# Second layer's gate/up products and down projection joined into one program per engine, with three down-weight chunks prepared ahead

## What was changed

The blocks of `layer1_stage` and `down1_stage` become one: each stage returns its five engine programs, and one block runs them one behind the other on each engine. Where the barrier stood, single semaphores now guard the reuse of banks and buffers (`factor_free`, `hi_home`, `lo_home`, `bank_free`, `hidden`, `down_factor_read`).

- The down factors are loaded at the start of layer 1, into the last two chunks of `hidden1`, and split in five parts, one every 16 steps from step 32 on.
- The first four down-weight chunks are loaded into the raw weight buffer as its halves come free in the last steps.
- In the last 16 product steps (160 to 175) the three factor matmuls, combines and splits of down chunks 0 to 2 and the splits of hidden chunks 0 and 1 are done.
- From then on the factor matmuls run three chunks ahead (two before), in the middle of a chunk.
- The accumulators get other banks; the low parts of the down weights are stored in reverse order, behind 36352 unused bytes per partition.

The diff, cut to its core:

```diff
@@ Up.pe_product
             if b == 1 and not more:
                 pe.wait_ge(self.u if k == 0 else self.h, 2 * o)
+                pe.wait_ge(*self.down_factor_read[k])
@@ class Down
+    AHEAD = 3
...
     def pe_chunk(self, pe, b, o):
...
-        if b == 0 and o + 2 < self.n:
-            self.pe_factor(pe, o + 2)
         pe.wait_ge(self.hlo, k + 1)
         if b == 0:
             pe.wait_ge(self.wlo, o + 1)
         for i in range(NJ):
+            t = NJ * b + i
+            if o == 0 and t in self.bank_free:
+                pe.wait_ge(*self.bank_free[t])
+            if b == 0 and i == 2 and o + self.AHEAD < self.n:
+                self.pe_factor(pe, o + self.AHEAD)
...
+class Down1(Down):
+    def low(self, o):
+        return self.w_lo[:, self.n - 1 - o, :]
+
+    def raw_slot(self, o):
+        return self.w_raw[:, (o + 2) % 4, :]
...
+    def factor_bank(self, o):
+        return self.bank[(2, 7, 0)[o] if o < 3 else 6 * (o % 2)]
...
+LRD1_PARTS = [slice(CH1 * P, CH1 * P + D)] + [slice(352 * n, 352 * (n + 1)) for n in range(4)]
+LRD1_HI_AT, LRD1_LO_AT = {32 + 16 * n: n for n in range(5)}, {34 + 16 * n: n for n in range(5)}
+DOWN1_FACTOR, DOWN1_COMBINE = {161: 0, 164: 1, 173: 2}, {162: 0, 165: 1, 174: 2}
+DOWN1_HI, DOWN1_LO = {163: 0, 166: 1, 175: 2}, {163: 0, 166: 1, 175: 2}
+HIDDEN1_HI, HIDDEN1_LO = {168: 0, 170: 1}, {169: 0, 171: 1}
@@ layer1_stage
-        lrd_raw = up.w_raw[0:96].rearrange("p a k c m -> p (a k c m)")[:, 0:CH1 * P + D]
+        lrd_raw = e.hid1[0:96, CH1 - 2:CH1, :].rearrange("p o t -> p (o t)")[:, 0:CH1 * P + D]
...
+        def sync(sp):
+            sp.dma_start(lr_raw[:, FIRST:], d["lr1"][:, FIRST:]).then_inc(lr_in, 16)
+            sp.dma_start(lrd_raw, d["lrd1"]).then_inc(lrd_in, 16)
+            for o in range(2, CH1):
+                up.sp_load(sp, o)
+            for o in range(4):
+                if o % 2 == 0:
+                    sp.wait_ge(up.eff[1], CH1 - 1 + o // 2)
+                e.down1.sp_load(sp, o)
...
+        stage.before_down = dict(
+            hidden=up.h, factor_free={0: (up.u, 2 * CH1 - 3), 1: (up.h, 2 * CH1 - 3), 2: (up.u, 2 * CH1 - 1), 3: (acc_s, len(units))},
+            hi_home={0: (up.wlo, 2 * CH1), 3: (up.mm, 4 * CH1)}, lo_home={8: (pv_mm, NJ * len(units))},
+            bank_free={0: (th_s, NJ * len(units) - 1), 1: (th_s, NJ * len(units)), 2: (up.h, 2 * CH1 - 1), 3: (rows_s, len(units)),
+                       4: (up.u, 2 * CH1), 5: (up.h, 2 * CH1)},
+            added=(acc_s, len(units)))
@@ down1_stage
+        down = e.down1 = Down1(nc, ctx, "down1", CH1, (ALU.mult, 2.0, ALU.add), e.bank, d["w_down1"], e.lrd1, e.hid1, True,
+                               e.down1_raw, None, (3, 4, 1, 5, 2, 7, 0, 6), 36352 // 4)
...
@@ build
+                layer1 = layer1_stage(nc, e, d, to_down1)
+                down1 = down1_stage(nc, e, d, out, layer1)
+                with nc.Block() as block:
...
+                    @block.tensor
+                    def _(pe):
+                        layer1.tensor(pe)
+                        down1.tensor(pe)
```

More of the change, by code:

```diff
@@ L296, with __init__ @@
 class Down:
-    def __init__(self, nc, ctx, tag, n, combine, bank, w_dram, lr, hid, ends, early, small=None):
+    AHEAD = 3
+    def __init__(self, nc, ctx, tag, n, combine, bank, w_dram, lr, hid, ends, early, small, acc, between=0):
         sb = lambda nm, s, d=F32: ctx.enter_context(nc.sbuf_tensor(f"{tag}_{nm}", s, d))
@@ L300, in __init__ @@
         self.n, self.combine, self.bank, self.w_dram, self.lr, self.hid = n, combine, bank, w_dram, lr, hid
-        self.ends = ends
+        self.ends, self.acc_banks = ends, acc
         self.w_raw, self.raw = early
@@ L304, in __init__ @@
         self.w_hi = sb("w_hi", [P, n, D], F32R)
+        if between:
+            sb("between", [P, between])
         self.w_lo = sb("w_lo", [P, n, D], F32R)
@@ L315, in acc, with raw_in @@
     def acc(self, t):
-        return self.bank[t]
-    def factor_bank(self, o):
-        return self.bank[4 + o % 2]
+        return self.bank[self.acc_banks[t]]
+    def low(self, o):
+        return self.w_lo[:, o, :]
+    def raw_slot(self, o):
+        return self.w_raw[:, o % 4, :]
+    def raw_in(self, o):
+        return self.raw[o % 4], 16 * (o // 4 + 1)
     def sp_load(self, sp, o):
[L323 to L326, removed]
+        if o >= 4:
+            sp.wait_ge(self.eff, o - 3)
+        sp.dma_start(self.raw_slot(o), self.w_dram[o * P:(o + 1) * P, :]).then_inc(self.raw_in(o)[0], 16)
     def pe_factor(self, pe, o):
+        if o in self.factor_free:
+            pe.wait_ge(*self.factor_free[o])
         if o >= 2:
@@ L335, in dve_combine @@
         dve.wait_ge(self.fac, o + 1)
-        dve.wait_ge(self.raw[o % len(self.raw)], 16 * (o // len(self.raw) + 1))
+        dve.wait_ge(*self.raw_in(o))
         if o >= 1:
@@ L340, in dve_combine @@
         dve.scalar_tensor_tensor(out=self.w_eff[:, :], in0=self.factor_bank(o)[:, :], scalar=scale,
-                                 in1=self.w_raw[:, o % len(self.raw), :], op0=op0, op1=op1).then_inc(self.eff, 1)
+                                 in1=self.raw_slot(o), op0=op0, op1=op1).then_inc(self.eff, 1)
     def act_whi(self, act, o):
+        if o in self.hi_home:
+            act.wait_ge(*self.hi_home[o])
         act.wait_ge(self.eff, o + 1)
@@ L347, in dve_wlo @@
     def dve_wlo(self, dve, o):
+        if o in self.lo_home:
+            dve.wait_ge(*self.lo_home[o])
         dve.wait_ge(self.whi, o + 1)
-        dve.tensor_tensor(self.w_lo[:, o, :], self.w_eff[:, :], f32(self.w_hi[:, o, :]), ALU.subtract).then_inc(self.wlo, 1)
+        dve.tensor_tensor(self.low(o), self.w_eff[:, :], f32(self.w_hi[:, o, :]), ALU.subtract).then_inc(self.wlo, 1)
     def act_hhi(self, act, b, o):
         k = self.n * b + o
+        act.wait_ge(self.hidden, 2 * o + b + 1)
         if k >= 2:
@@ L383, in pe_chunk, with low, raw_slot, raw_in @@
             last.then_inc(self.mm, 1)
[L386 to L396, removed]
+class Down0(Down):
     def factor_bank(self, o):
         return self.bank[3 if o == 1 else 4 + o % 2]
[L401 to L435, removed]
+class Down1(Down):
+    def low(self, o):
+        return self.w_lo[:, self.n - 1 - o, :]
+    def raw_slot(self, o):
+        return self.w_raw[:, (o + 2) % 4, :]
+    def raw_in(self, o):
+        return self.raw[o % 2], 16 * (o // 2 + 1)
+    def sp_load(self, sp, o):
+        if o >= 2:
+            sp.wait_ge(self.raw[o % 2], 16 * (o // 2))
+        super().sp_load(sp, o)
+    def factor_bank(self, o):
+        return self.bank[(2, 7, 0)[o] if o < 3 else 6 * (o % 2)]
 def qkv_stage(nc, e, d, att):
@@ L1076, in attention_stage @@
         stage.before_down = dict(
-            maxima_done=(reduced, NJ * REP * GROUPS), values_out=(att_out, GROUPS), values_done=(pv_mm, GROUPS), hidden=up.h,
+            factor_free={0: (reduced, NJ * REP * GROUPS), 3: (att_out, GROUPS)}, hidden=up.h,
             hi_home={0: (up.wlo, 2 * CH0), 2: (up.mm, 4 * (CH0 - 1)), 4: (up.mm, 4 * CH0), 10: (up.u, 2 * CH0),
@@ L1091, in down0_stage @@
         sem = lambda n: nc.alloc_semaphore(n)
-        down = e.down0 = DownBehindUp(nc, ctx, "down0", CH0, (ALU.mult, 1.0, ALU.mult), e.bank, d["w_down0"], e.lrd0, e.hid,
-                                      e.down0_raw, small)
+        down = e.down0 = Down0(nc, ctx, "down0", CH0, (ALU.mult, 1.0, ALU.mult), e.bank, d["w_down0"], e.lrd0, e.hid, False,
+                               e.down0_raw, small, (2, 3, 0, 1, 4, 5, 6, 7))
         before = attention.before_down
-        down.maxima_done, down.values_out, down.hidden = before["maxima_done"], before["values_out"], before["hidden"]
+        down.factor_free, down.hidden = before["factor_free"], before["hidden"]
         down.hi_home, down.lo_home = before["hi_home"], before["lo_home"]
@@ L1653, in down1_stage, with gpsimd @@
-def down1_stage(nc, e, d, out):
+        def sync(sp):
[7 more added lines that the diff above has]
+                e.down1.sp_load(sp, o)
+        def gpsimd(pool):
+            for k in range(2):
+                up.pool_lo(pool, 0, k)
+            pool_value(pool, 0)
+            for o in range(CH1):
+                for r in range(16):
+                    if 16 * o + r in HIDDEN1_LO:
+                        e.down1.pool_hlo(pool, 0, HIDDEN1_LO[16 * o + r])
+                    up.pool_step(pool, o, r)
+                    n, s = divmod(16 * o + r, U_STEPS)
+                    for j in range(NJ):
+                        if s == SCORES_AT[j] + MASK_AT:
+                            pool_mask(pool, n, j)
+                    if s == 16 and n + 1 < len(units):
+                        pool_value(pool, n + 1)
@@ new lines, in scalar @@
+        def scalar(act):
+            act.wait_ge(e.lr1_in, 32)
+            act.activation(lr1[:, 0:D], e.den[0:96, 0:D], ACT.Copy).then_inc(lr_hi, 1)
+            act.activation(lr1[:, D:FIRST], e.lr1_right[:, :], ACT.Copy).then_inc(lr_hi, 1)
+            for t in range(NJ):
```

(188 more changed lines are left out.)

172 lines of the change are left out of this document (2 added, 170 removed).

## What the kernel has to compute

```python
xn = _layernorm(x)                                  # (2, 512, 512)
# attention of layer 1: 4 heads of 128, sigmoid weights, no projections but sign vectors
out = einsum('bhts,bshd->bthd', where(causal, sigmoid(scores * 4.0), 0.0), V)
# feed-forward of layer 1, each linear with a low-rank addition
h1 = x @ w1.T + 2.0 * (x @ A1.T) @ B1.T             # 512 -> 1376
h3 = x @ w3.T + 2.0 * (x @ A3.T) @ B3.T             # 512 -> 1376
g  = silu(h1) * h3
return g @ w2.T + 2.0 * (g @ A2.T) @ B2.T           # 1376 -> 512
```

## Baseline

| | before |
|---|---|
| median of 3 runs | 719.05 us (716.56 to 719.7) |
| the profiled execution, device time | 718.95 us |
| its span in the trace | 717.2 us |
| TensorE (PE) busy | 687.6 us, 96% |
| VectorE (DVE) busy | 415.0 us, 58% |
| ScalarE (ACT) busy | 293.1 us, 41% |
| GpSimd (POOL) busy | 237.6 us, 33% |
| mean granted TensorE clock | 0.976 of full speed |

### Profiler output for the unedited kernel

The page is one execution under the profiler, slowest core; times in us unless marked ns, Lnnn a source line. Parts: engine busy times, 40 slices in busy tenths (PEclk is TensorE's granted clock), DMA queues, the critical chain, the costliest instruction groups (busy, mean ns, idle before and its releaser), DMA issues. The chain is left out here.

```text
span 717.2 us, 10113 instructions
## 1 busy us (share of the span) xinstructions
PE 687.6 (96%) x3606; PEld 519.9 (72%) x3606; DVE 415.0 (58%) x982; ACT 293.1 (41%) x548; POOL 237.6 (33%) x241
## 2 busy tenths in 40 slices
PE   8997999999999999999999999879999999978998
PEld 7876666666666666666787788757888888856886
DVE  6634876776676676664377650297554554635611
ACT  4213255554555455455344232254334444332421
POOL 4465022332222222222234535233232322203443
PEclk9999799999999999999999999969999999997999
DMA  9328515323313232311155500020000100103211
GB/s 304 106 91 234 127 31 134 75 73 73 72 44 73 74 80 70 83 45 45 48 179 164 192 16 1 22 87 30 31 30 30 60 30 1 42 7 97 60 58 59
DMA packets 23147, 55.19 MB, mean 77 GB/s; under 512 B 3733, under 2 KB 4089, under 8 KB 22041
## 3 DMA queue, kind: packets, MB, share of 16 engines
q1 hardware_dynamic: 22840, 54.41, 26.5%
q10 hardware_dynamic: 256, 0.13, 0.1%
HBM read 42.86 MB, written 11.54 MB: 76 GB/s over the span
## 5 line engine op out<-in xcount | busy, mean ns | idle before, releaser
L956 DVE CUSTOM_DVE_ANT_0 bank<-bank,mask 128x512 f32<-128x512 f32 (+3 forms) x256 | 118.4, 523 | 64.1 <-PE bank L1010 63.9
L214 POOL TENSOR_TENSOR up_w_lo<-up_w_eff,up_w_hi 128x512 fp32r<-128x512 f32 x50 | 66.3, 1335 | 121.7 <-ACT up_w_hi L210 121.7
L52 PE MATMUL bank<-x0T_hi,up_w_hi 128*128 128x512 f32 x224 | 97.1, 434 | 4.8 <-DVE up_gated L280 2.5
L364 POOL TENSOR_TENSOR down_h_lo<-hidden,down_h_hi 128x512 fp32r<-128x512 f32 x50 | 65.8, 1316 | 106.6 <-ACT down_h_hi L359 106.5
L910 ACT ACTIVATE probs<-bank 128x512 f32<-128x512 f32 x160 | 85.3, 598 | 28.2 <-PE bank L1032 25.4
L54 PE MATMUL bank<-x0T_lo,up_w_hi 128*128 128x512 f32 x224 | 89.9, 401 | 0.0
L53 PE MATMUL bank<-x0T_hi,up_w_lo 128*128 128x512 f32 x224 | 89.5, 399 | 0.0
L52 PE MATMUL bank<-down_w_hi,down_h_hi 128*128 128x512 f32 x200 | 79.5, 398 | 1.1 <-DVE down_w_lo L349 0.7
L875 POOL TENSOR_SCALAR_AFFINE_SELECT probs<-probs 128x512 f32<-128x512 f32 x64 | 40.0, 637 | 122.1 <-ACT probs L910 122.1
L53 PE MATMUL bank<-down_w_hi,down_h_lo 128*128 128x512 f32 x200 | 78.9, 395 | 0.0
L54 PE MATMUL bank<-down_w_lo,down_h_hi 128*128 128x512 f32 x200 | 78.9, 394 | 0.0
(11 more groups left out here) (146 smaller groups left out, 1275.2 us busy)
## 6 DMA issues: line engine op xcount, KB each, us to landing
w_raw<-in_w_gate_up SPq DMA_DIRECT2D x25, 512.0 KB, 4.2
w_raw<-in_w_down SPq DMA_DIRECT2D x25, 256.0 KB, 2.7
q_stack<-q_hi SPq DMA_DIRECT2D x32, 128.0 KB, 3.5
att<-att_T SPq DMA_DIRECT2D x16, 256.0 KB, 2.1
q_hi<-rope_hi SPq DMA_DIRECT2D x8, 256.0 KB
q_lo<-rope_lo SPq DMA_DIRECT2D x8, 256.0 KB
q_stack<-q_lo SPq DMA_DIRECT2D x16, 128.0 KB, 3.7
attention_or_xn<-att SPq DMA_DIRECT2D x16, 128.0 KB
```

Source lines behind the costliest of these rows:

```text
L52: pe.matmul(out, w_hi, m_hi, start=first, stop=False, skip_group_check=True)
L214: pool.tensor_tensor(self.half(self.w_lo[:, o % 2], k), self.half(self.w_eff, k), f32(self.half(self.w_hi[:, o % 2], k)), ALU.subtract).th ...
L364: pool.tensor_tensor(self.h_lo[:, k % 2, :], self.hid[:, o, b * S:(b + 1) * S], f32(self.h_hi[:, k % 2, :]), ALU.subtract).then_inc(self.h ...
L956: dve.tensor_tensor_reduce(out=own, in0=own, in1=e.mask[:, S - w:S], scale=1.0, scalar=NEG, op0=ALU.add, op1=ALU.max, accum_out=rmax[:, i, ...
```

## Forecast, written ahead of the run

TensorE was taken to bound the kernel in the last product steps and the down projection, with an idle gap between. The terms -8.67 - 3.03 + 0.7 + 0.4 = -10.6 us gave 708.4 us, range 706.0 to 711.2.

## Timing with the edit

New time over old: 0.990, so faster.

The changed kernel takes 710.0 us (median of 4 runs, 709.45 to 710.49) against 717.8 us for the kernel before (median of 4 runs): the ratio is 0.990, with a 95% interval of 0.9873 to 0.9927. That is 7.8 us less. The profiled execution took 710.41 us, with a span of 708.7 us. That of the kernel before took 718.95 us, 1.15 us above its median here; 13 more runs of that kernel beside each of the two groups of experiments gave medians of 717.05 and 716.81 us.

A forecast was written before the change was run, and what follows sets the result against it.

The forecast's parts named there:

- The gap as a whole: Between layer 1's last transpose and the first down product: all 8.67 us of TensorE idle time go.
- the prediction's list of the gap: The 8.67 us were said to hold the barrier, the first raw weights' load and one chain of combine and splits.
- The clock: In the down projection: with no idle stretch left, TensorE's clock should stay up, saving 3.03 us more.
- The three factor matmuls that come back onto the path: Factor matmuls that ran inside the gap return to TensorE's path, costing 0.7 us.
- the 0.4 us for small waits: Allowance of 0.4 us for small waits; combines and splits moved into the last steps were said to lie off the path.
- one road to a slower kernel: VectorE and ScalarE waits delay attention splits; some 14 us preparation replaces 11 us on TensorE's path: 722 us; slower, chance 0.02.

## Looking back

### Why the prediction was right, and where its sum was off

The kernel was forecast at 708.4 us (706.0 to 711.2) and took 710.0 us, 7.8 us less than before.

The main cause: TensorE no longer stands still between the product steps of layer 1 and the down projection. Its last transposes and its first down product started 9.27 us apart and start 0.36 us apart now, 8.91 us less (the forecast's 8.67 us counts from the end of the transposes); and as it does not stand still, its clock does not fall, and the down projection takes 61.80 us from first to last matmul in place of 64.85, another 3.05 us less. Point by point:

- **The gap as a whole.** It was said that all of the 8.67 us of idle time would go, since chunks 0 to 2 are ready and give TensorE 8 us of work. This held. Which part did it? With the barrier put back and the preparation kept, TensorE needed 2.99 us from transposes to product; without the chunks prepared ahead and without a barrier, 4.07 us; with no chunks ahead and the barrier, 4.99 us. The other 9.27 - 4.99 = 4.28 us of the kernel before are, by its rows, two waits of 2.15 us: VectorE split the down factors before its tail, which the prediction's list of the gap left out, and the first combine waited for the raw down weights. The parts overlap. With the preparation kept and the barrier back the kernel took 711.2 us, about 6 us less than the kernel before; joined, with the factors split early but no chunk ahead, it took 713.98 us, 3.1 us less than the kernel before beside it (717.05). So the preparation ahead carries more of the gain than the join.
- **The clock.** It was said that an unbroken stretch keeps it up, for 3.03 us. In the kernel before it was granted 0.80 in the microsecond from 644 and 0.50 from 645 us, after TensorE had done nothing but 0.7 us of factor matmuls since 640.1. In the changed kernel it stayed at 1.00, and the forecast 3.03 us were measured as 3.05. How long a pause it takes is not settled. In the joined kernel without chunks ahead (4.07 us from transposes to product, two factor matmuls at the start of the pause and one in the middle) it stayed at 1.00. In the same kernel with the barrier (4.99 us, idle from 642.74 to 644.38 us and then three factor matmuls) it fell to 0.50 before 646 us. These are one trace each, and the second is the slowest of ten runs, 2.4 us above their median. The fall cost less there: 0.50 until 652.46 us, 5.33 us behind the first down product, which is 2.7 us, against 3.03 us in the kernel before. The Trainium skill, "TensorE: Matmul & The Clock Gate", section "Wait — 56ns, not 53.3ns?", gives 426.7 ns from start to start of matmuls with 512 columns at the lower level and 215.7 ns at the higher. The trace of that kernel with the barrier agrees with the first (twelve starts from 647.69 to 652.38 us, 426 ns apart on average), and the kernel before not quite with the second (128 matmuls in 29.00 us at 1.00, 227 ns each).
- **The three factor matmuls that come back onto the path.** Put at 0.7 us; measured 0.73 us in the last 28 us of the product steps.
- **The step that was off** is the 0.4 us for small waits, with its reason that the preparation moved into the product steps lies off the path. For the combines and splits of the last 16 steps that is right: no wait of TensorE there, though VectorE's busy time in four microseconds rose from 1.11 to 2.34 us. But the five splits of the down factors, spread over steps 34 to 98, were judged by the busy shares of the last steps and not by what stands behind them in the queue. In step 66 one of them held a combine of the gate/up weights back; ScalarE stood waiting for it with the attention's tanh behind it, and TensorE waited in the end (0.75 us). In step 82 another stood before VectorE's own split of the attention weights, and TensorE waited for that (0.96 us). The product steps grew by 1.71 us. With these splits at other steps and nothing else changed, 1.71 us were gone from the stretch and the kernel took 706.61 us.
- **Their length.** Such a split takes 0.52 us alone, and 1.28 and 1.50 us at the two costly places, where GpSimd ran its own subtraction (1.29 and 1.52 us). Each ended 0.39 us behind GpSimd's subtraction, as if VectorE had stood still until that was through. With the split one place later in step 82, it took 0.90 us and the following VectorE split of 128x128 took 1.25 us, its shortest being 0.28. A combine with one input in PSUM took 0.68 us beside GpSimd (541.42 us in the kernel before), as elsewhere. The Trainium skill, "GPSIMD Engine Reference", section "8. Key points", says that GpSimd shares its SBUF interfaces with VectorE and that VectorE instructions with two SBUF inputs contend with it; the traces agree.
- **The sum.** Forecast -10.6 us; from step 64 of layer 1 to the end, -8.91 - 3.05 + 0.73 + 1.71 + 0.04 (the tail) = -9.48 us. The two profiled executions differ by 8.54 us, since the changed kernel came to step 64 0.98 us later; the medians differ by 7.8 us, since the traced execution of the kernel before was slower than its median by more than that of the changed kernel. The part ahead of step 64 varies from one execution to the next: its end ranges from 536.88 to 540.26 us over eight traces, and two traces of the same changed kernel have 539.29 and 540.26. Outside the stretch the profiled execution of the kernel before took 718.95 - 178.89 = 540.06 us, those of the seven joined or split-again kernels 538.6 to 542.0, 540.2 on average; so no cost of the change is seen there. Whether a typical execution of the kernel before has a stretch as long as the traced one (its mean clock was 0.976, those of the 26 later runs 0.975 to 0.986) was not tried; this stays open.
- **Luck.** The forecast started from 719.05 us, where more runs of the same kernel gave 717.8. The gain was put 2.8 us too high (10.6 against 7.8), and the time came out only 1.6 us off, because the start was 1.25 us too high as well. From 717.8 us the same sum gives 707.2 us.

The forecast named one road to a slower kernel: waits of the engines for one another that put all 14 us of preparation on TensorE's path. In kind this is how the 1.71 us came about, but two instructions took that road and not all.

### What to carry to other kernels

A gap at a stage's seam is made of several waits that overlap: the tail of the slowest engine, the barrier, late loads, one chain of preparation. Take them all away, or measure what each leaves; here, with all preparation in place, the barrier alone was worth 2.5 us of 9.5 in the traces. When TensorE loses its clock in the gap, the work behind pays for it too, 3 us here. When an instruction is put into an engine's free time, look not only at the busy share but at the next instruction in its queue and at who waits for that one, and whether GpSimd is running beside it: two instructions of half a microsecond cost 1.71 us, and the same ones nine steps later cost nothing.

### What the runs showed of the hardware that was not expected

- A clock that fell in a shorter gap: in one trace 4.99 us from transposes to product with three factor matmuls in them brought it to 0.50, and in another 4.07 us with the same three did not. The fall cost 3.03 us behind the gap of 9.27 us and 2.7 us behind that of 4.99 us.
- A VectorE subtraction of 32x352 elements took 0.52 us alone and 0.68 to 1.50 us beside a GpSimd subtraction, and in the four rows read it ended 0.38 to 0.39 us behind the end of that one; a scalar_tensor_tensor of 128x128 took 0.28 us alone and up to 1.25 us beside it.
- Two traces of the same kernel reach the same instruction of layer 1 almost 1 us apart, and traces of kernels with the same instruction order up to there 3.4 us apart. TensorE's wait for the transfers of q_stack (in layer 0) alone sums to 1.8 us in some traces and 3.8 us in others.
